# An attention and expert-routing layer on one core: two steps of TensorE moved ahead of others, and one step of VectorE

### What does this kernel compute?

```python
def step(S, inp):
    q_t, k_t, v_t, b_g, b_beta = inp
    S = S * jnp.exp(b_g)[..., None, None]
    kv = jnp.einsum('mbhk,mbhkv->mbhv', k_t, S)
    dv = (v_t[None] - kv) * b_beta[..., None]
    S = S + k_t[..., :, None] * dv[..., None, :]
    o_t = jnp.einsum('mbhk,mbhkv->mbhv', q_t, S)
    return (S, o_t)
```

### What was edited?

On PE, inside each half, the replication of the keys (quarters 0 and 1, for DVE) now stands ahead of the memory read of chunk 2, and that of the queries (quarters 2 and 3, for ACT) behind it. Also on PE, the Gram product of chunk 0 now stands ahead of `rows(4 + hh)`. Since the banks are taken in turn, DVE's order follows: it does `chunk_systems(u, 0)` ahead of `queries_for_memories`.

```diff
                     corrections(v, vh, 1)
                     update_and_outputs(v, 1)
+                replicate(u, (0, 1), to_dve)
+                if not first:
+                    memory_read(v, vh, 2)
                 replicate(u, (2, 3), to_act)
-                if not first:
-                    memory_read(v, vh, 2)
-                replicate(u, (0, 1), to_dve)
                 if not first:
                     corrections(v, vh, 2)
                     update_and_outputs(v, 2)
...
                     memory_read(v, vh, 3)
                     corrections(v, vh, 3)
+                gram(u, 0)
                 rows(4 + hh)
-                gram(u, 0)
                 if not first:
                     update_and_outputs(v, 3)
...
                 memories(decayed_corrections, 3)
+                chunk_systems(u, 0)
                 queries_for_memories(u, first)
-                chunk_systems(u, 0)
                 memories(update_memories, 3)
```

More of the change, by code:

```diff
@@ L674, in half @@
                     update_and_outputs(v, 1)
-                replicate(u, (2, 3), to_act)
+                replicate(u, (0, 1), to_dve)
                 if not first:
                     memory_read(v, vh, 2)
-                replicate(u, (0, 1), to_dve)
+                replicate(u, (2, 3), to_act)
                 if not first:
```

### Where does the old version spend its time?

One profiled execution on the slowest core, in us unless ns is written; L12 is line 12 of the kernel. 1 busy time (PEld: TensorE's weight loads), 2 busy tenths in 40 slices (PEclk: granted clock), 3 DMA queues, 4 the chain that ended last, 5 costly groups with the idle time before them and its releaser, 6 DMA issues. The chain is left out here.

```text
span 6425.8 us, 196140 instructions
## 1 busy us (share of the span) xinstructions
PE 4353.9 (68%) x78513; PEld 3783.6 (59%) x78513; DVE 4763.1 (74%) x9508; ACT 3429.9 (53%) x6010; POOL 3506.8 (55%) x2081
## 2 busy tenths in 40 slices
PE   1676666677666677666667766667766666756993
PEld 1566566666566666666666656656666666654662
DVE  3788888888888888888888888888888888870003
ACT  1565555565655565555556565556555556641220
POOL 3765555665555666555666555566655566641004
PEclk6788888888888888888888888888888888877996
DMA  2000000000000000000000000000000000012214
GB/s 96 2 6 6 6 6 6 6 5 4 5 6 6 6 6 6 6 6 6 6 6 5 4 5 6 6 6 6 6 6 6 6 6 6 4 56 101 74 56 114
DMA packets 77479, 109.71 MB, mean 17 GB/s; under 512 B 20576, under 2 KB 66208, under 8 KB 75424
## 3 DMA queue, kind: packets, MB, share of 16 engines
q1 hardware_dynamic: 67616, 71.42, 3.5%
q0 software_dynamic: 8960, 25.39, 1.3%
HBM read 57.89 MB, written 38.89 MB: 15 GB/s over the span
## 5 line engine op out<-in xcount | busy, mean ns | idle before, releaser
L1567 POOL TENSOR_TENSOR state<-state,gc_end 128x512 f32<-128x512 f32 x512 | 618.7, 1226 | 1614.6 <-PE bank L595 1574.3
L572 PE MATMUL bank<-state,ke 128*64 128x64 f32 x16384 | 639.8, 247 | 262.0 <-DVE lg L1304 140.3
L572 PEld LDWEIGHTS bank<-state,ke 128*64 128x64 f32 x16384 | 603.8, 160 | 329.4 <-issue 188.5
L608 PE MATMUL last_two<-dvs,kte 128*64 128x64 f32 x16384 | 666.5, 242 | 184.2 <-DVE dvs L1277 184.2
L1251 DVE TENSOR_TENSOR last_two<-last_two,prod 128x31 f32<-128x31 f32 (+15 forms) x1984 | 692.9, 349 | 70.1
L589 PE MATMUL bank<-rhs,te 128*64 128x64 f32 x8192 | 402.5, 250 | 478.3 <-DVE rhs L1270 252.6
L608 PEld LDWEIGHTS last_two<-dvs,kte 128*64 128x64 f32 x16384 | 607.3, 156 | 193.1 <-DVE dvs L1277 191.4
L1249 DVE TENSOR_TENSOR prod<-bd,last_two 128x31 f32<-128x31 f32 (+15 forms) x1984 | 670.3, 338 | 68.3
L797 ACT ACTIVATE te<-tt 32x256 f32<-32x256 f32 x1024 | 421.9, 412 | 558.9 <-DVE tt L1254 548.3
L847 ACT ACTIVATE ke<-kq 32x512 f32<-32x512 f32 x1024 | 643.2, 628 | 138.1 <-DVE kq L1202 124.4
L589 PEld LDWEIGHTS bank<-rhs,te 128*64 128x64 f32 x8192 | 335.8, 159 | 557.0 <-DVE rhs L1270 504.8
(11 more groups left out here) (256 smaller groups left out, 10282.5 us busy)
## 6 DMA issues: line engine op xcount, KB each, us to landing
w_sb<-in_L_ffn_W_dram SPq DMA_DIRECT2D x16, 1024.0 KB, 9.5
expert_rows<-ke SPq DMA_DIRECT2D x1, 8192.0 KB, 21.9
xrows<-expert_rows SPq DMA_DIRECT2D x16, 512.0 KB, 8.5
expert_outputs<-yrow POOLq DMA_DIRECT2D x16, 512.0 KB, 3.4
xt<-_attn_hidden_states_dram SPq DMA_DIRECT2D x32, 128.0 KB, 2.9
xr<-_attn_hidden_states_dram SPq DMA_DIRECT2D x32, 128.0 KB, 2.1
x_after_attention<-xr SPq DMA_DIRECT2D x32, 128.0 KB, 1.7
xo<-x_after_attention SPq DMA_DIRECT2D x32, 128.0 KB, 3.8
```

The source lines that it names most:

```text
L572: mm = pe.matmul(bank_mem[g][s, q % 4 * DK:q % 4 * DK + DK], ke[:, c, r, q, s], state[:, hh * HQ + q, r, :], start=(r == 0), stop=(r == 1))
L608: mm = pe.matmul(bank_upd[g][s, (q % 4) * P + r * DK:(q % 4) * P + r * DK + DK], kte[:, r, q, s], dvs[:, q, :], start=True, stop=True)
L1567: pool.tensor_tensor(sv, sv, gc_end[:, vh, 4 * g:4 * g + 4, c].unsqueeze(2).broadcast_to([P, 4, 2 * DK]), ALU.mult).then_inc(sem(f"state_f ...
```

### How fast was the old version?

| | |
|---|---|
| median of 3 runs | 6428.99 us (6427.48 to 6432.03) |
| the profiled execution | 6427.48 us, its span 6425.8 us |
| mean granted TensorE clock | 0.834 of full speed |
| DVE busy | 4763.1 us, 74% of the span |
| PE busy | 4353.9 us, 68% |
| POOL busy | 3506.8 us, 55% |
| ACT busy | 3429.9 us, 53% |

### What was predicted before the run?

DVE was taken as the bound. 32 halves with hh = 1 at 2.1 us and 31 with hh = 0 at 3.7 make 182 us; added to 6427.5, plus 1.5 for the median, 6611 us; range 6530 to 6680.

### Faster or slower?

Change in run time: +2.8%.

The changed kernel takes 6612.5 us (median; 6609.7 to 6619.4), the kernel before 6428.7 in the same comparison: a ratio of 1.0285, with a 95% interval of 1.027 to 1.030. It is 184 us slower.

The account below looks back on a forecast made before the run.

Parts of the forecast that it names:

- The late queries: Query products behind the memory read on PE make ACT's copies late; POOL's L1580 starts 3.7 us late, with nothing hiding it.
- The exclusion: DVE operations with two SBUF operands and POOL instructions wait for each other; L1196 takes about 2.7 us, L1202 about 2.3.
- The state update: DVE's state update of chunk 2 waits for POOL's late fade and starts 3.3 to 3.4 us late each half.
- q_rotated: End of POOL's query rotation, which the first Gram product waits for: 3.56 us late.
- The delay of the update of chunk 3 is the delay of the half: From that update on PE sets the pace, so its lateness lengthens the half: 2.1 us (hh = 1), 3.7 (hh = 0).
- The second edit gives part back: Gram product ahead of rows: alone, update of chunk 3 1.9 us early (hh = 1), 0.35 early in the other half.
- The clock: First Gram product on PE: 3.63 us at the slow level, 2.09 at the fast; fast taken in two halves of three.
- The half ahead of the loop: It has no memory step; taken at nothing, its keys some 2 us earlier and its queries as much later.
- the contention does not grow: Rival: POOL starts 3.7 us late but finds DVE out of its way; 81 us lost, 6510; chance 0.13.
- Copies off the path: Rival: ACT's query copies are not on the path, only the second edit counts; 6357, or 6390 with the clock; chance 0.05.
- it cancels: Rival: the first edit costs what the second gives, no change; chance 0.04.
- The falling clock: Rival: new stands of PE make the clock fall in nearly every half, Gram products at the slow level; 6680; chance 0.17.

Follow-up runs that it names:

- e5: Kernel before, PE's and DVE's order untouched, only ACT's two copies of the queries moved behind its exponentials of the decays: 6635.3 us, ratio 1.0318.
- e3: Changed kernel with DVE's L1196 and L1202 reading one operand from PSUM instead of both from SBUF (keys written are not the rotated ones): 6531.6 us.
- e2: Kernel before with only the second place changed: first Gram product ahead of the rows, DVE's chunk system ahead of its queries step: 6392.3 us, ratio 0.9943.
- e1: Kernel before with only the first place changed: keys ahead of the memory read of chunk 2, queries behind it: 6653.5 us, ratio 1.0352.
- e7: Changed kernel with POOL's fade of chunk 2 directly behind L1580 instead of behind L1582: 6699.7 us, ratio 1.042.
- e6: Changed kernel with the first place in the order queries, keys, memory read: 6516.1 us, ratio 1.0136.

### Why was the prediction right, step by step, and where it was not?

- **The late queries.** Forecast: L1580 3.7 us late, nothing hides it. In the trace 3.76. e5 shows that late queries alone, by 2.6 us there, are enough for a loss of 207 us, with slower Gram products in it.
- **The exclusion.** Forecast: L1196 about 2.7 us and L1202 about 2.3, with ends at 2880.15 and 2885.9. In the trace 2.40 and 2.28, with ends at 2880.19 and 2885.95 when laid over. L1196 was shorter only because it began later: the memory read reached DVE 0.93 us late and not 0.74, so L1192 was 0.63 us late, not 0.3. That error cost nothing, since L1196 had to wait for the end of L1580 in either case. The Trainium skill's rule that DVE instructions with two SBUF inputs contend with GpSimd ("GPSIMD Engine Reference", section 1, Specifications) agrees with e3: with one input in PSUM the contention is gone, and with it 81 us.
- **The state update** 3.34 us late, with a new wait: in the trace 3.38, and 65.4 us in 63 waits for POOL's L1567. **q_rotated** 3.56 us late: 3.36 in the trace. Here two errors cancelled by luck: the sum had the first fade start at the end of L1202 and take 1.03 us, but it started 0.83 us before that end and took 1.73 (median), so it ended where the sum had it, within 0.1 us.
- **The delay of the update of chunk 3 is the delay of the half.** In the mean over the loop that update is 2.55 us late with hh = 1 and 3.28 with hh = 0; the halves are 2.39 and 3.30 us longer. This step held.
- **The second edit gives part back.** e2 has it at 37 us.
- **The clock, mis-sized in both halves.** I took the Gram product at the slow level in one half of three after the change. It was so in 1 of 62 halves of the loop. And I took the slow Gram product of the earlier trace rows for every half with hh = 1 in the kernel before; it takes over 3 us in 13 of 31 and 2.08 or 2.09 in the other 18. So the term for hh = 1 was taken against the wrong baseline. The forecast was 2.1 us for hh = 1 and 3.7 for hh = 0; the means over the loop are 2.39 and 3.30. The statement that the second edit gives 1.9 us in each half with hh = 1 falls with it: e2 has that half's update 0.85 us early in the mean.
- **The half ahead of the loop** was taken at nothing and is 5.1 us longer. I weighed the earlier keys against the later queries. But there, with no memory step, nothing stands between the keys and the Gram product, and DVE has a single wait of 9.3 us for it:

```profile
201.39 3.68 PE L533 MATMUL bank<-kq,ke 128*64 128x64 f32 x64 [10.16 <-POOL kq L1587]
205.00 2.98 PE L508 MATMUL bank<-row_group,select 128*128 128x128 f32 x16
```

The product waits 10.16 us for the queries, runs at the slow level behind that stand (granted clock 0.50), and the rows, which used to be made in that time, come after it.

The sum by the trace: 5.1 + 31 x 2.39 + 31 x 3.30 = 181.5 us in the loop and ahead of it. In the half behind the loop the update of chunk 3 is 2.3 us late, where the sum had 2.1; together 183.8, and 184 was measured. The forecast of 182 (6611 us, measured 6612.5) is thus closer than its terms deserve, and that is luck: 31 x 2.1 against 31 x 2.39 is 9 short, 31 x 3.7 against 31 x 3.30 is 12 over, and 5 were missing ahead of the loop. Of the signs named in advance, the wait for L517 before L1192 is gone too, and DVE waits 1.27 us for the Gram product behind L1277.

Of the rivals, "the contention does not grow" is refuted by the two durations and by e3, which is what such a kernel measures: 6532. "Copies off the path" is refuted by e5, "it cancels" by e1 and e2. The falling clock did not come in the changed kernel, but e7 shows that it was a real risk: the same chain with a longer stand of PE costs 87 us.

### What carries over to other kernels?

Ask of a product that is moved not only who reads it, but how long the chain behind its reader is: a few products of 1 us, moved ahead of others, delayed a POOL chain of six rotations and two fades, of which the second fade had ended 0.1 us before DVE took it. Before moving work by a microsecond on one engine, lay the lists of DVE and POOL over each other, and see which POOL instruction each DVE operation with two SBUF operands would meet. And read a baseline from more than one pass of the loop: a single half showed a duration that 18 of 31 did not have.

### What did the runs show of the hardware?

- A DVE `tensor_tensor` of 128x1024 with both operands in SBUF, started while a POOL `tensor_tensor` ran, ended 1.08 to 1.09 us behind the end of that POOL instruction in all 127 cases of the changed kernel (L1196 and L1202; 3150.20 behind L1580 at 3149.13 and 3155.96 behind L1582 at 3154.88 are two of them, 1.07 and 1.08 by the rounded rows) and in e6 (2923.72 behind 2922.63). Its own undisturbed duration is 1.22 us. So what it costs goes by the time that the POOL instruction has left, 1.94 us for L1196 in e6. Where only 0.06 us were left (L1202 at the end of a fade, in the kernel before) it took its plain 1.22 us.
- The POOL instruction behind such a DVE operation is lengthened in turn: the rotation L1581 took 3.23 us instead of 2.37 in the changed kernel, a fade 1.73 instead of 1.05.
- With one of the two operands in PSUM the same shape takes 1.224 or 1.225 us in every one of 64 halves (e3), beside the same POOL instructions.
- The same 64 products took 2.08 us behind a stand of TensorE of 1.53 us (changed kernel, granted clock 1.00), and 3.38 us behind one of 3.02 us (e7, granted clock 0.57). In between and beyond, both occur: behind 2.07 us they took over 3 us in 13 of 31 halves (kernel before, hh = 1), behind 1.98 us in none of 31 (hh = 0), behind 3.0 us in 31 of 31 and in 14 of 31 (e7, hh = 1 and 0).
